# A decoder layer on one core: the last step of three layer normalisations by ScalarE instead of VectorE

**Profiler page.** The page is one execution under the profiler, slowest core; times in us unless marked ns, Lnnn a source line. Parts: engine busy times, 40 slices in busy tenths (PEclk is TensorE's granted clock), DMA queues, the critical chain, the costliest instruction groups (busy, mean ns, idle before and its releaser), DMA issues.

```text
span 968.4 us, 23259 instructions
## 1 busy us (share of the span) xinstructions
PE 887.6 (92%) x8784; PEld 683.9 (71%) x8784; DVE 632.8 (65%) x1180; ACT 358.9 (37%) x569; POOL 173.8 (18%) x198
## 2 busy tenths in 40 slices
PE   4478999999999999999999999999999999999874
PEld 3247687787868687787868687787868687776744
DVE  6336586766767586766767586766767586765542
ACT  2042524343352525343352525343352525334230
POOL 2001030302222030302222030302222030302111
PEclk9578999999999999999999999999999999988976
DMA  5740212204040312204040312204040312200000
GB/s 173 196 144 14 90 48 73 76 13 124 22 123 11 110 35 76 69 12 122 22 123 11 111 35 76 69 12 123 22 123 11 110 35 75 61 13 6 12 1 12
DMA packets 64303, 62.76 MB, mean 65 GB/s; under 512 B 9016, under 2 KB 60472, under 8 KB 63952
## 3 DMA queue, kind: packets, MB, share of 16 engines
q1 hardware_dynamic: 64272, 62.33, 21.5%
HBM read 41.04 MB, written 20.97 MB: 64 GB/s over the span
## 4 chain that ended last, share of the span: by engine, by line
issue 40%; PE 34%; DVE 13%; POOL 7%; SPq 2%; ACT 2%; DMA 1%; POOLq 0%; DVEq 0%; ACTq 0%
PE ps_B L407 15%; POOL cq_lo L1064 5%; PE ps_B L434 5%; PE ps_A L407 3%; DVE nmax L852 2%; PE ps_A L455 2%; DVE r L814 2%; PE ps_A L477 2%; PE ps_B L608 1%; SPq L320 1%; DVE h_f L963 1%; PE ps_B L633 1%; POOL rs L1037 1%; PE ps_B L588 1%; DVE mv L820 1%
## 5 line engine op out<-in xcount | busy, mean ns | idle before, releaser
L852 DVE TENSOR_REDUCE nmax<-ps_A 128x4 f32<-128x1024 f32 (+1 forms) x96 | 116.8, 1219 | 26.6 <-PE ps_A L455 24.4
L1064 POOL TENSOR_TENSOR cq_lo<-x,cq_hi 128x512 fp32r<-128x512 f32 x32 | 40.7, 1273 | 435.1 <-ACT cq_hi L764 435.1
L745 ACT COPY cv<-ps_B 120x512 f32<-120x512 f32 x32 | 18.8, 587 | 198.3 <-PE ps_B L434 198.3
L455 PE MATMUL ps_A<-mask_b,ident_b 128*128 128x256 bf16 (+1 forms) x384 | 92.0, 322 | 0.0
L407 PE MATMUL ps_B<-w_xo_hi,cq_hi 128*128 128x256 f32 x256 | 74.0, 289 | 9.0 <-POOL cq_lo L1064 9.0
L775 ACT ACTIVATE p_x<-ps_B 120x1024 f32<-120x1024 f32 x64 | 65.6, 1025 | 44.0 <-PE ps_B L593 43.3
L859 DVE STREAM_TRANSPOSE turned<-ps_A 128x512 f32<-128x512 f32 x32 | 22.8, 712 | 86.8 <-PE ps_A L510 86.8
L726 ACT ACTIVATE p_old<-ps_A 128x1024 f32<-128x1024 f32 x64 | 65.5, 1024 | 34.3 <-PE ps_A L455 34.3
L407 PE MATMUL ps_B<-x_hi,w_xq_hi 128*128 128x256 f32 x256 | 74.5, 291 | 0.0
L917 DVE TENSOR_REDUCE nmax_x<-ps_B 128x8 f32<-128x960 f32 x64 | 71.0, 1147 | 3.8 <-PE ps_B L573 3.7
L407 PE MATMUL ps_B<-w_xo_hi,cq_lo 128*128 128x256 f32 x256 | 72.3, 282 | 0.0
(11 more groups left out here) (140 smaller groups left out, 2213.4 us busy)
## 6 DMA issues: line engine op xcount, KB each, us to landing
q_st<-scr_q_hi SPq DMA_DIRECT2D x128, 64.0 KB, 2.1
k_st<-scr_k_hi SPq DMA_DIRECT2D x128, 64.0 KB, 2.1
x_T<-in_xT SPq DMA_DIRECT2D x16, 256.0 KB, 2.9
scr_q_hi<-q_hi SPq DMA_DIRECT2D x16, 256.0 KB, 3.1
scr_q_lo<-q_lo SPq DMA_DIRECT2D x16, 256.0 KB, 3.3
scr_k_hi<-k_hi SPq DMA_DIRECT2D x16, 256.0 KB, 3.4
scr_k_lo<-k_lo SPq DMA_DIRECT2D x16, 256.0 KB, 3.5
q_st<-scr_q_lo SPq DMA_DIRECT2D x64, 64.0 KB, 2.1
```

Source lines behind the costliest of these rows:

```text
L455: mm = nc.tensor.matmul(diag, ident_b[:], mask_b[:, which, 0:per, :], start=False, stop=True, skip_group_check=True)
L852: nc.vector.tensor_reduce(dst, src, AX.X, ALU.max, negate=True).then_inc(s, 1)
L1064: nc.gpsimd.tensor_tensor(lo, o_raw[n % 2][:], hi.bitcast(F32), ALU.subtract).then_inc(sems["pool_b"], 1)
```

**Starting point.**

- time, median of 3 runs: 966.6 us (963.73 to 969.36)
- the profiled execution: its own time, its span: 970.21 us, 968.4 us
- mean granted TensorE clock: 0.955
- TensorE (PE) busy: 887.6 us, 92%
- VectorE (DVE) busy: 632.8 us, 65%
- ScalarE (ACT) busy: 358.9 us, 37%
- GpSimd (POOL) busy: 173.8 us, 18%
- DVE normalisation of x1 and x2 (line 824), 128x256: 64 instructions, 407 ns each
- DVE normalisation of the output (line 824), 128x256: 32 instructions, 407 ns each
- POOL `rs` (power -0.5), 128x2: 48 instructions, 715 ns each
- POOL `ve` (plus eps), 128x2: 48 instructions, 259 ns each

**Reference program.**

```python
def _layernorm(x, axis=-1, eps=1e-05):
    m = jnp.mean(x, axis=axis, keepdims=True)
    v = jnp.var(x, axis=axis, keepdims=True)
    return (x - m) / jnp.sqrt(v + eps)

x = _layernorm(x + _L0_attn_ref(x, L0_attn_Wq, L0_attn_Wk, L0_attn_Wv, L0_attn_Wo), axis=-1)
x = _layernorm(x + _L0_xattn_ref(x, ctx_768, L0_xattn_Wq, L0_xattn_Wk, L0_xattn_Wv, L0_xattn_Wo, L0_xattn_bo), axis=-1)
x = _layernorm(x + _L0_ffn_ref(x, L0_ffn_weight, L0_ffn_aux_weight1, L0_ffn_aux_weight2, L0_ffn_bias), axis=-1)
```

**Patch.** The two instructions that apply mean and 1/sqrt(v + eps) are done by ScalarE as `Identity(scale * x + bias)`, with 1/sqrt(v + eps) as scale and minus the mean times that as bias, one value of each per partition. GpSimd makes the bias with two more instructions of 128x2: one ahead of `ve` (minus the mean) and one behind `rs` (the product). ScalarE's list of steps gets S.xn, R.xn and C.nrm at their places in `ORDER`; VectorE's loses them. Waits on the normalised tensors and the store follow.

```diff
-    "dve_r": "add stat0 stat1 aggr0 aggr1 norm0 norm1".split(),
-    "pool_r": "veps rstd x1b".split(),
+    "dve_r": "add stat0 stat1 aggr0 aggr1".split(),
+    "act_r": "norm0 norm1".split(),
+    "pool_r": "nmean veps rstd turn x1b".split(),
...
             def store(b):
-                wait(sp, "dve_c", b, "out1")
+                wait(sp, "act_c", b, "out1")
...
                 elif fill == "x1t":
-                    wait(pe, "dve_r", b, "norm1")
+                    wait(pe, "act_r", b, "norm1")
...
                 if fill == "x2t":
                     slot_free("C", fill, b)
-                    wait(pe, "dve_s", b, "norm1")
+                    wait(pe, "act_s", b, "norm1")
...
+            def normalise(dst, res, turned_mean, rstd, name):
+                for t in range(NT):
+                    nc.scalar.activation(dst[:, t, :], res[:, t, :], ACT.Identity, bias=turned_mean[:, t:t + 1],
+                                         scale=rstd[:, t:t + 1]).then_inc(sems[name], 1)
+
+            def r_(fill, b, again):
+                if fill == "xn":
+                    wait(act, "pool_r", b, "turn")
+                    if again:
+                        wait(act, "pe_b", b - 1, "x1t")
+                        wait(act, "pool_r", b - 1, "x1b")
+                    normalise(x1, r1, mr1, rs1, "act_r")
+
+            def s_(fill, b, again):
+                if fill == "xn":
+                    wait(act, "pool_s", b, "turn")
+                    if again:
+                        wait(act, "pe_c", b - 1, "x2t")
+                        wait(act, "dve_c", b - 1, "add")
+                    normalise(x2, r2, mr2, rs2, "act_s")
...
+                elif fill == "nrm":
+                    wait(act, "pool_c", b, "turn")
+                    normalise(y_n, r2, mr2, rs2, "act_c")
...
-            run_iterations(act, {-1: other_weights, 0: output_weights}, X=x_step, A=a, R=nothing, B=b_, S=nothing, C=c_)
+            run_iterations(act, {-1: other_weights, 0: output_weights}, X=x_step, A=a, R=r_, B=b_, S=s_, C=c_)
...
-            def normalise(dst, res, mv, rstd, name):
-                for t in range(NT):
-                    nc.vector.tensor_scalar(dst[:, t, :], res[:, t, :], mv[:, t, 0:1], rstd[:, t:t + 1], ALU.subtract,
-                                            ALU.mult).then_inc(sems[name], 1)
...
-            def rstd(mv, ve, rs, name, b, eps_step, aggr):
+            def rstd(mv, ve, rs, nm, mr, name, b, eps_step, rstd_step):
 
                 s = sems[name]
+                nc.gpsimd.tensor_scalar(nm[:], mv[:, :, 0], -1.0, None, ALU.mult).then_inc(s, 1)
                 nc.gpsimd.tensor_scalar(ve[:], mv[:, :, 1], EPS, None, ALU.add).then_inc(s, 1)
                 wait(pool, name, b, eps_step)
                 nc.gpsimd.tensor_tensor(rs[:], ve[:], half[:], ALU.pow).then_inc(s, 1)
+                wait(pool, name, b, rstd_step)
+                nc.gpsimd.tensor_tensor(mr[:], nm[:], rs[:], ALU.mult).then_inc(s, 1)
```

More of the change, by code:

```diff
@@ L100 @@
     "pool_b": [f"o_lo{n}" for n in range(4)],
[L101 to L105, removed]
+    "dve_s": "add stat0 stat1 aggr0 aggr1".split(),
+    "act_s": "norm0 norm1".split(),
+    "pool_s": "nmean veps rstd turn".split(),
+    "act_c": "y_hi tanh out0 out1".split(),
+    "dve_c": "y_lo bias add stat0 stat1 aggr0 aggr1".split(),
+    "pool_c": "nmean veps rstd turn".split(),
 }
@@ L174, in build_layer @@
         rs1 = sb("rs1", [P, NT])
+        mr1 = sb("mr1", [P, NT])
+        nm1 = sb("nm1", [P, NT])
         x1 = sb("x1", [P, NT, D])
@@ L194, in build_layer @@
         rs2 = sb("rs2", [P, NT])
+        mr2 = sb("mr2", [P, NT])
+        nm2 = sb("nm2", [P, NT])
         x2 = sb("x2", [P, NT, D])
@@ L882, in r_ @@
                     dve.wait_ge(ld_x, 16 * b + 16)
+                    if again:
+                        wait(dve, "act_r", b - 1, "norm1")
                     layer_stats(r1, slot("R", fill)[:, :, 0:D], x_n, st1, mv1, "dve_r", b)
[L884 to L889, removed]
             def b_(fill, b, again):
@@ L943, in s_ @@
                     wait(dve, "pool_r", b, "x1b")
+                    if again:
+                        wait(dve, "act_c", b - 1, "out1")
                     layer_stats(r2, slot("S", fill)[:, :, 0:D], x1b, st2, mv2, "dve_s", b)
[L945 to L949, removed]
             def c_(fill, b, again):
@@ L968, in c_ @@
                     layer_stats(r2, h_f[:], x2, st2, mv2, "dve_c", b)
-                elif fill == "nrm":
-                    wait(dve, "pool_c", b, "rstd")
-                    normalise(y_n, r2, mv2, rs2, "dve_c")
             n_set = [0]
@@ L1048, in r_ @@
                     wait_apart(pool, ("dve_r", b, "aggr1"))
-                    rstd(mv1, ve1, rs1, "pool_r", b, "veps", "aggr1")
+                    rstd(mv1, ve1, rs1, nm1, mr1, "pool_r", b, "veps", "rstd")
                 elif fill == "xn":
-                    wait(pool, "dve_r", b, "norm1")
+                    wait(pool, "act_r", b, "norm1")
                     if again:
@@ L1068, in s_ @@
                     wait_apart(pool, ("dve_s", b, "aggr1"))
-                    rstd(mv2, ve2, rs2, "pool_s", b, "veps", "aggr1")
+                    rstd(mv2, ve2, rs2, nm2, mr2, "pool_s", b, "veps", "rstd")
             def c_(fill, b, again):
@@ L1073, in c_ @@
                     wait_apart(pool, ("dve_c", b, "aggr1"))
-                    rstd(mv2, ve2, rs2, "pool_c", b, "veps", "aggr1")
+                    rstd(mv2, ve2, rs2, nm2, mr2, "pool_c", b, "veps", "rstd")
             def ones_rows():
```

**Forecast.** TensorE was taken to bound the steady passes. To 966.6 us the forecast added 19.5 for the passes and about 1 for the tail, less perhaps 1 from the freed VectorE: about 986 us, range 975 to 996.

**After the run.** The edit cost 2.5% of the run time.

The changed kernel takes 991.4 us (median of 4, 990.0 to 991.9) where the kernel before takes 966.3 (median of 4): ratio 1.0254, 95% interval 1.0237 to 1.0272. It is slower by 25 us. The profiled execution took 991.35 us, with a span of 989.5 us.

The account below looks back on a forecast made before the run.

Parts of the forecast that it names:

- TensorE does not wait for VectorE's normalisation, so freeing VectorE brings nothing: Steady passes: x2's transposes waited for VectorE's normalisation only twice, 4.8 us, feed-forward products for x_lo twice, 3.0 us.
- the relief: VectorE loses three normalising pairs per batch, 0.73 us each; this was to give back perhaps 1 us.
- The cast of x2 is held in ScalarE's list behind a normalisation that waits for GpSimd: ScalarE, each pass: first layer's normalisation precedes cv's copy and cast x_hi, which would end at 302.5 or 302.6, not 300.83.
- The size of the hold-up: Ahead of the feed-forward products: 1.3 us of new TensorE idleness in each of 15 passes, 19.5 us.
- ScalarE's pair: First layer's normalisation on ScalarE: two activations of 128x256, estimated at 0.8 us from a 128x512 cast of 0.59.
- Nothing gives it back later in the pass: Rest of the pass: everything later follows from TensorE's own events, so the 1.3 us stays lost.
- The tail: End of the kernel: a chain of two normalisations, each with two more GpSimd operations, adds about 1 us.
- The way to the other side: Rival: delay fits the slack before the feed-forward products and VectorE's relief shortens waits for maxima; 962 us, faster 0.04.

**Why the prediction was right, and where it fell short.**

**The main cause of the 25 us.** ScalarE now does the first layer's normalisation of this batch ahead of the copy of cv and the cast of the previous batch's x2, and this normalisation has to wait for GpSimd. TensorE needs the cast for its feed-forward products and stands still for about 1.45 us more in each of 14 passes and for 1.76 in the fifteenth, where less work stands around them and the longer chain of x2's own normalisation counts too: 22.1 us in all. This was shown by moving that one step behind the cast, which gave 968.7 us instead of 991.4; by putting that one normalisation back on VectorE with the other two left on ScalarE, 968.7 as well; and by moving it alone to ScalarE, 990.6. GpSimd's two new operations are part of the hold-up: without them the changed kernel took 982.6 us, so they are worth some 9 of the 25; with the step moved behind the cast they are still done and cost next to nothing.

**"TensorE does not wait for VectorE's normalisation, so freeing VectorE brings nothing": right in the sum.** VectorE's busy time fell by 31 us. With the harmful step moved, so that only the relief and the longer chains are left, the kernel took 968.7 us against 967.2, ratio 1.0023 (1.0007 to 1.0039); nothing of the relief can be seen in the time. The forecast had granted 1 us for it. The traces show two small effects of the second layer's normalisation that cancel, and the forecast had neither. Before, the load of the weights for x2's transposes did wait for VectorE's normalisation in nearly every pass (0.76 us at 299.55), which the list of waits of the products does not show. With that normalisation on ScalarE, the transposes began 1.72 us after the first product of cv instead of 1.81, and the mask products behind them also came some 0.05 us closer. But TensorE's wait for VectorE's maxima ahead of the products of k and q, in 14 passes, grew from 4.8 us in all to 6.4 with the step moved, about 0.11 us a pass. A pass took 54.49 us before and 54.47 with the step moved.

**"The cast of x2 is held in ScalarE's list behind a normalisation that waits for GpSimd": right**, and confirmed by the runs named above. Of the two steps held behind it only the cast is the previous batch's, where the forecast put both there; the copy of cv is this batch's, which changes nothing in the sum. The Trainium skill, page PSUM — Partial Sum Buffer, section Engine vs sequencer instructions, calls the queues of ScalarE, VectorE and GpSimd strict FIFO. By that rule the trace agrees: the transposes that the cast reads ran from 304.26 to 304.86, and the cast began only at 306.90, though ScalarE stood idle until 305.44 (for 1.71 us).

**The size of the hold-up: 1.3 us forecast, 1.45 measured.** Counted from the end of the first layer's statistics on VectorE (298.71 before, 303.50 after):

| event | before | forecast | after |
|---|---|---|---|
| GpSimd's last operation ends | 1.35 | 1.9 | 1.75 |
| ScalarE's pair ends | | 2.7 | 3.03 |
| `x_hi` ends | 2.12 | 3.8 | 3.98 |
| `x_lo` ends | 3.17 | 4.6 | 4.70 |
| feed-forward products begin | 3.41 | 4.7 | 4.76 |

The term that was too small is ScalarE's pair: 0.8 us was put in from a cast of 128x512, and it took 1.09, two instructions of 593 ns each that overlap a little. GpSimd's operations were put in too long (0.20 to 0.22 us each, where up to 0.38 had been allowed), which hid part of this. The Trainium skill, page ScalarE: Activation LUTs, section What ACT_TABLE_LOAD costs, gives 186 ns + 0.833 ns per element for an ACTIVATE with immediate scale and bias, about 93 ns more for each per-partition operand, and an overlap of about 93 ns. For 256 elements and two such operands that is an estimated 585 ns, and 1.08 us for a pair; the trace agrees, with 593 ns and 1.09 us. By the table the feed-forward products began 4.76 us after the statistics, close to the 4.7 of the forecast. The remaining tenth or so of a microsecond lies on the other side of the comparison: TensorE reached the mask products, the last work ahead of this place, 3.16 us after the statistics instead of 3.29. This is the gain named above at the transposes of x2. In the run with only the first normalisation on ScalarE, where x2's is still VectorE's, the transposes began 1.83 us after the first product of cv (299.19 to 301.02) and there was no such gain.

Two readings of the pass give the 1.45 us. From the start of the mask products to that of the feed-forward products it is 0.15 us before (302.00 to 302.15) and 1.60 after (306.66 to 308.26). From one pass to the next it is found in GpSimd's addition of the bias, nine passes apart. Kernel before:

```profile
301.43 1.29 POOL L1056 TENSOR_TENSOR x1b<-x,bo_b 128x512 f32<-128x512 f32 x1 [1.38 <-DVE x L824]
...
791.83 1.28 POOL L1056 TENSOR_TENSOR x1b<-x,bo_b 128x512 f32<-128x512 f32 x1 [1.37 <-DVE x L824]
```

Changed kernel:

```profile
306.69 1.27 POOL L1074 TENSOR_TENSOR x1b<-x,bo_b 128x512 f32<-128x512 f32 x1 [1.44 <-ACT x L786]
...
810.16 1.27 POOL L1074 TENSOR_TENSOR x1b<-x,bo_b 128x512 f32<-128x512 f32 x1 [1.44 <-ACT x L786]
```

And the kernel with the step moved behind the cast:

```profile
300.70 1.30 POOL L1074 TENSOR_TENSOR x1b<-x,bo_b 128x512 f32<-128x512 f32 x1 [1.51 <-ACT x L786]
...
790.96 1.30 POOL L1074 TENSOR_TENSOR x1b<-x,bo_b 128x512 f32<-128x512 f32 x1 [1.50 <-ACT x L786]
```

A pass takes 54.49 us before, 55.94 after, and 54.47 with the step moved. The timeline gives this wait as only 1.21 us, since it counts from the modelled end of the last mask product (307.05), while before the next products had started 0.24 us ahead of that end.

**"Nothing gives it back later in the pass": right.** The pass is longer by the 1.45 us that the one place shows, and the small gain and the longer wait for maxima named above cancel within it.

**The tail: 1 us forecast, 1.85 measured.** In the last two steps of the last batch nothing else is left to do, so there a longer normalisation counts in full: TensorE's wait for the last x2 rose from 3.89 to 4.82 us, and from the start of the last feed-forward products to the store it took 8.99 us (978.06 to 987.05) instead of 8.07 (957.78 to 965.85). The sum is then 22.1 + 1.85 = 23.9 us. The spans of the two profiled executions differ by 21.1, and 2.9 us have to be added to that for the one stretch in which the kernel before was granted less clock (50.9 us at 0.87 against 48.0 at 0.93): 24.0. The medians differ by 25.0; the last microsecond is not placed, and it is small beside what executions differ in: those of the kernel before lie between 963.8 and 971.1 us, and GpSimd's first bias addition stood at 84.15 us before, 85.42 after, and at 82.20 with the first normalisation alone on ScalarE. The whole forecast, 986 us, was 5 short: 2.6 in the passes (22.1 instead of 19.5), 0.85 in the tail, 1 for a relief that did not come, and about 1 that is not placed.

**The way to the other side** was that the delay stays within the slack ahead of the feed-forward products, and that VectorE's relief shortens TensorE's waits for its maxima. There was such slack, but it was small: in the kernel before `x_lo` ended at 301.88 and the products' weights began to load at 302.12. And the waits for maxima did not shorten: they were 16.8 us in all before, and 17.4 with the step moved.

**What to carry to other kernels.**

An engine that is 37% busy is not free at the place where work is put: what counts is what stands behind the new step in its list, and how early each of those is wanted. Here one step that waits 1.7 us for GpSimd, put ahead of a cast that TensorE needs, cost 23 us; the same step behind that cast cost next to nothing. Before moving work to another engine, take the moment when its inputs are ready and ask what that engine would have done in the meantime; and price an activation with two per-partition operands by a row of that form, not by a plain cast.

**What the runs showed of the hardware that was not expected.**

A GpSimd operation of 128x2 got shorter once VectorE's normalisation was gone. In the kernel before, `ve` of the first layer took 0.38 us in 12 of 16 batches, where it ran beside VectorE's two normalising instructions (298.87, beside 298.76 to 299.49), and 0.22 to 0.25 us in all other places; in the changed kernel it takes 0.22 us everywhere. With only the first normalisation on ScalarE, `nm` runs beside VectorE's pair instead (300.42, beside 300.23 to 300.96): it took 0.30 to 0.31 us in 12 batches there, and 0.22 to 0.23 us in the changed kernel. The Trainium skill, page SBUF — State Buffer, section Who interferes with whom, says that VectorE's tensor_scalar can, in a mode that uses both pairs of ports, take the pair that GpSimd needs, and that the second to issue then waits for the whole instruction. The trace agrees that there is a delay; whether VectorE ran in that mode is not shown here, and the size, 0.16 us, is less than the 0.30 us that the first of VectorE's two instructions had still to run (298.87 to 299.17), and no run here separates the port from another cause.
